# A two-layer graph and expert network on one core: reordered weight preparation, an additive triangle in the scan stage, one expert slot fewer per pass

### What does this kernel compute?

```python
x = x + L0_gnn(layernorm(x), adj)    # convolutions, exp(-distance) * adj, gated update
x = x + L0_ffn(layernorm(x))         # selective scan (Mamba2), chunks of 128
x = x + L1_gnn(layernorm(x), adj)    # normalized adjacency
x = x + L1_ffn(layernorm(x))         # 8 experts, 2 per token

# L0_ffn, the part that the change touches:
ss = cs[..., :, None] - cs[..., None, :]            # cs: running sums of dt * A
Lmat = exp(where(tril(ones((T, T))), ss, -inf))
Y_diag = einsum('bcln,bcsn,bhcls,bcshp->bclhp', Cc, Bc, Lmat, xdt)

# L1_ffn:
gates = sum over the 2 chosen experts of (prob / sum of both) * onehot
y = einsum('neh,ech->nec', silu(x @ w1.T) * (x @ w3.T), w2)
out = einsum('ne,nec->nc', gates, y)
```

### What does the change do?

Six parts:

- Start: the identity matrix is no longer loaded in a block of its own ahead of the first phase, but behind the first tokens. The high and low parts of the late weights (conv2, its tap sums, w_hh, w_ih) are made inside the first step rather than ahead of it, on POOL, ACT and DVE.
- Scan: instead of four minimum operations of 128x512 for each step and a product with a 0/1 mask, a triangle with -1e30 in it is added to the running sums in two operations of 128x1024. The masked copy Gm is gone; W is the product of the exponentials and the B-C products as they stand in PSUM.
- Scan, order on PE: the transposes into p_xh, which share their PSUM banks with the B-C products, come behind the output products and wait for W_ready of the step before.
- Experts: 71 slots in each pass rather than 72.
- Experts: the first load of the second pass waits for the scatters of the filled slots (a count made at run time, register values, at least 64), not for those of all slots.
- The blocks of the dispatch and expert phases end without a drain of POOL.

```diff
-            sp.dma_start(vecs[:], w["gnn_vecs"]).then_inc(vecs_in, 16)
-            sp.dma_start(lr_cols[:], w["lr_const"]).then_inc(consts, 16)
...
                     hold(sp, mv_done, T * (s.t - 1))
                     sp.dma_start(X[:, bass.ts(s.t, T), :], x_dram[bass.ts(s.t, T)].rearrange("t p d -> p t d")).then_inc(x_in[s.p], 16)
+                    if isinstance(s.t, int) and s.t == 0:
+                        sp.dma_start(vecs[:], w["gnn_vecs"]).then_inc(vecs_in, 16)
+                        sp.dma_start(lr_cols[:], w["lr_const"]).then_inc(consts, 16)
+                        sp.dma_start(eye[:], w["eye"]).then_inc(eye_in, 16)
...
-            pool.wait_ge(w_in[CONV2], 16)
-            taps = stages[CONV2][:].rearrange("p (k d) -> p k d", k=TAPS)
-            sums = tap_sums[:].rearrange("p (k d) -> p k d", k=EVEN)
-            pool.tensor_tensor(sums[:, 0:ODD], taps[:, 0:2 * ODD:2], taps[:, 1:2 * ODD:2], ALU.add).then_inc(sums_ready, 1)
-            pool.tensor_copy(sums[:, ODD], taps[:, 2 * ODD]).then_inc(sums_ready, 1)
             pool.wait_ge(pad_clear, 1)
             def body(s):
                 a, b = s.back(1), s.back(2)
                 if s.live():
                     layer_norm_rstd(pool, s, mv, veps, minus_half, rstd, mv_done, veps_done, rstd_done, xn_ready)
+                if isinstance(s.t, int) and s.t == 0:
+                    pool.wait_ge(w_in[CONV2], 16)
+                    taps = stages[CONV2][:].rearrange("p (k d) -> p k d", k=TAPS)
+                    sums = tap_sums[:].rearrange("p (k d) -> p k d", k=EVEN)
+                    pool.tensor_tensor(sums[:, 0:ODD], taps[:, 0:2 * ODD:2], taps[:, 1:2 * ODD:2], ALU.add).then_inc(sums_ready, 1)
+                    pool.tensor_copy(sums[:, ODD], taps[:, 2 * ODD]).then_inc(sums_ready, 1)
...
             act.preload_act_table(ACT.Exp)
-            for k, (dst, src) in enumerate(weights):
+            def high_part(k):
                 act.wait_ge(w_in[k], 16)
-                act.activation(dst.hi[:], stages[k][:], ACT.Copy).then_inc(w_hi, 1)
-            act.wait_ge(sums_ready, 2)
-            act.activation(conv2s.hi[:], tap_sums[:], ACT.Copy).then_inc(w_hi, 1)
-            act.wait_ge(bn_ready, 11)
-            act.wait_ge(loaded, 16)
+                act.activation(weights[k][0].hi[:], stages[k][:], ACT.Copy).then_inc(w_hi, 1)
+            for k in range(FIRST):
+                high_part(k)
...
                     act.activation(xs.hi[:, s.p], p_xT[:], ACT.Copy).then_inc(x_hi_f, 1)
                     act.activation(xf[:, s.p], p_xT[:], ACT.Copy).then_inc(x_hi_f, 1)
+                    if isinstance(s.t, int) and s.t == 0:
+                        high_part(CONV2)
...
+                    if isinstance(s.t, int) and s.t == 0:
+                        high_part(CONV2 + 1)
+                        act.wait_ge(bn_ready, 11)
...
                     for h in (h1f, h1.hi):
                         act.activation(h[:, :, :, INNER], p1, ACT.Relu, bias=scales[:, 2:3], scale=scales[:, 0:1]).then_inc(h1_hi_f, 1)
+                    if isinstance(s.t, int) and s.t == 0:
+                        act.wait_ge(sums_ready, 2)
+                        act.activation(conv2s.hi[:], tap_sums[:], ACT.Copy).then_inc(w_hi, 1)
+                        high_part(CONV2 + 2)
...
-                    dve.wait_ge(w_hi, len(weights) + 1)
-                    for dst, src in [(weights[k][0], stages[k]) for k in range(FIRST, len(weights))] + [(conv2s, tap_sums)]:
+                    for n, (dst, src) in enumerate(((conv2, stages[CONV2]), (w_hh, stages[CONV2 + 1]))):
+                        dve.wait_ge(w_hi, FIRST + n + 1)
                         dve.tensor_tensor(dst.lo[:], src[:], dst.hi[:].bitcast(F32), ALU.subtract).then_inc(w_split_rest, 1)
...
+                    if isinstance(a.t, int) and a.t == 0:
+                        dve.wait_ge(loaded, 16)
+                        dve.wait_ge(consts, 16)
+                        dve.wait_ge(bn_ready, 11)
...
+                    if isinstance(a.t, int) and a.t == 0:
+                        for n, (dst, src) in enumerate(((conv2s, tap_sums), (w_ih, stages[CONV2 + 2]))):
+                            dve.wait_ge(w_hi, FIRST + 2 + n + 1)
+                            dve.tensor_tensor(dst.lo[:], src[:], dst.hi[:].bitcast(F32), ALU.subtract).then_inc(w_split_rest, 1)
...
-            pe.wait_ge(w_split_first, FIRST)
-            pe.wait_ge(bn_ready, 11)
+            pe.wait_ge(eye_in, 16)
...
                     pe.wait_ge(x_hi_f, 2 * (s.t + 1))
+                    if isinstance(s.t, int) and s.t == 0:
+                        pe.wait_ge(w_split_first, FIRST)
...
                 if live(v):
                     dve.wait_ge(q["dec_ready"], 16 * (v + 1))
-                    dve.wait_ge(q["Gm_ready"], 2 * (v + 1))
+                    dve.wait_ge(q["G_done"], v + 1)
                     need(dve, q["Y_done"], v - 1)
                     for g in range(G):
-                        gm = Gm[:, v % 2, g].rearrange("p (a n) -> p a n", a=1).broadcast_to([P, HEADS, NB])
+                        gm = p_hG[:, g, 0:NB].rearrange("p (a n) -> p a n", a=1).broadcast_to([P, HEADS, NB])
                         dve.tensor_tensor(W[:, v % 2, g], dec[:, g], gm, ALU.mult).then_inc(q["W_ready"], 1)
+                if live(s):
+                    dve.wait_ge(cum_in[s % 2], 16 * (s // 2 + 1))
+                    rows = cum[:, s % 2].rearrange("p h (g b l) -> p h g b l", g=G, b=2)
+                    for b in range(2):
+                        out = rows[:, :, :, b] if b == 0 else late[:, s % 2]
+                        dve.tensor_tensor(out, rows[:, :, :, b], never[:].rearrange("p (a b l) -> p a b l", a=1, b=1).broadcast_to([P, HEADS, G, P]), ALU.add).then_inc(q["masked"], 1)
                 if live(d):
                     dve.wait_ge(q["xh_done"], d + 1)
                     need(dve, q["Y_done"], d - 1)
                     dt = table[:, d * T:(d + 1) * T, DT].rearrange("p t (h a) -> p t h a", a=1).broadcast_to([P, T, HEADS, HD])
                     dve.tensor_tensor(xdt[:, d % 2].rearrange("p t (h e) -> p t h e", h=HEADS), p_xh.rearrange("p t (h e) -> p t h e", h=HEADS), dt, ALU.mult).then_inc(q["xdt_ready"], 1)
                 if live(s):
-                    dve.wait_ge(cum_in[s % 2], 16 * (s // 2 + 1))
-                    for g in range(G):
-                        for b in range(2):
-                            own = table[:, s * T + 2 * g + b, NEG_CUM].rearrange("p (h a) -> p h a", a=1).broadcast_to([P, HEADS, P])
-                            l0 = g * N + b * P
-                            rows = cum[:, s % 2, :, l0:l0 + P]
-                            out = rows if b == 0 else late[:, s % 2, :, g]
-                            dve.scalar_tensor_tensor(out=out, in0=own, scalar=-1.0, in1=rows, op0=ALU.mult, op1=ALU.min).then_inc(q["clamped"], 1)
                     for tap in range(TAPS - 1):
                         shift = TAPS - 1 - tap
...
-                if live(d):
-                    dve.wait_ge(q["G_done"], d + 1)
-                    need(dve, q["W_ready"], 2 * (d - 1))
-                    for g in range(G):
-                        dve.tensor_tensor(Gm[:, d % 2, g], p_hG[:, g, 0:NB], mask[:], ALU.mult).then_inc(q["Gm_ready"], 1)
...
-                if live(d):
-                    need(pe, q["Gm_ready"], 2 * d)
-                    pe.wait_ge(q["xs_ready"], d + 1)
-                    for j in range(T):
-                        for k in range(2):
-                            last = pe.transpose(p_xh[:, j, k * P:(k + 1) * P], xs[:, d % 3, k, j * P:(j + 1) * P], eye[:])
-                    last.then_inc(q["xh_done"], 1)
...
                         for k in range(2):
                             last = pe.matmul(p_ss[:, j:j + 1], sq[:, k, j * P:(j + 1) * P], ones[:], start=k == 0, stop=k == 1)
                     last.then_inc(q["ss_done"], 1)
+                if live(d):
+                    need(pe, q["W_ready"], 2 * d)
+                    pe.wait_ge(q["xs_ready"], d + 1)
+                    for j in range(T):
+                        for k in range(2):
+                            last = pe.transpose(p_xh[:, j, k * P:(k + 1) * P], xs[:, d % 3, k, j * P:(j + 1) * P], eye[:])
+                    last.then_inc(q["xh_done"], 1)
                 if live(d):
...
-SLOTS = TOPK * PASS
+RUN = PASS - 1
+SLOTS = TOPK * RUN
...
-        block = ctx.enter_context(nc.Block())
+        block = ctx.enter_context(nc.Block(no_gpsimd_drain=True))
...
+            then(dve.tensor_copy(filled[:], ends[:, 0, EX - 1:EX]))
...
+        block = ctx.enter_context(nc.Block(no_gpsimd_drain=True))
...
+            return 0 <= t < TICKS and t % (RUN + DRAIN) < RUN
...
+            return o // RUN, o % RUN, o % XG, o // XG
+        def sends(p, slots):
+            return len(range(p, slots, XG))
...
                 if u == 0 and k:
                     sp.wait_ge(q["padded"], 16 * EX)
-                    for p in range(XG):
```

(61 more changed lines are left out.)

### Where does the old version spend its time?

One profiled execution on the slowest core, in us unless ns is written; L12 is line 12 of the kernel. 1 busy time (PEld: TensorE's weight loads), 2 busy tenths in 40 slices (PEclk: granted clock), 3 DMA queues, 4 the chain that ended last, 5 costly groups with the idle time before them and its releaser, 6 DMA issues. The chain is left out here.

```text
span 1265.5 us, 23407 instructions
## 1 busy us (share of the span) xinstructions
PE 1044.5 (83%) x6778; PEld 915.9 (72%) x6778; DVE 862.1 (68%) x2186; ACT 714.8 (56%) x1566; POOL 412.2 (33%) x415
## 2 busy tenths in 40 slices
PE   1999999999995856888997785577319999799997
PEld 1988889898884823566665574466319999699996
DVE  4576767677658538999999955799825555355553
ACT  3566565656552247888888835666215555355553
POOL 4233232323216500001000012556733444434444
PEclk9999999999995577888889877788559999899999
DMA  4121213121001022222222106553334444233331
GB/s 155 52 75 43 83 41 83 41 75 50 33 1 28 0 71 67 56 57 55 68 67 67 35 1 200 144 159 102 111 97 127 146 126 130 78 91 97 97 98 42
DMA packets 83146, 99.54 MB, mean 79 GB/s; under 512 B 9595, under 2 KB 68994, under 8 KB 82922
## 3 DMA queue, kind: packets, MB, share of 16 engines
q1 hardware_dynamic: 72778, 74.70, 21.7%
q0 software_dynamic: 8832, 21.26, 4.8%
q10 hardware_dynamic: 1440, 2.40, 0.5%
HBM read 72.70 MB, written 27.21 MB: 79 GB/s over the span
## 5 line engine op out<-in xcount | busy, mean ns | idle before, releaser
L1596 PE MATMUL e_p_y<-w,e_gT 128*128 (+1 forms) x864 | 119.8, 275 | 0.0
L862 POOL TENSOR_TENSOR m_rs<-m_ms,m_minus_half 128x4 f32<-128x4 f32 x16 | 23.2, 1450 | 295.3 <-ACT m_ms L895 295.3
L1543 DVE TENSOR_TENSOR e_g<-e_sl,e_p_h 128x342 f32<-128x342 f32 x144 | 73.6, 511 | 64.7 <-ACT e_sl L1521 58.7
L1596 PEld LDWEIGHTS e_p_y<-w,e_gT 128*128 128x128 f32 (+1 forms) x864 | 107.6, 191 | 0.4 <-issue 0.4
L87 PE MATMUL e_p_h<-w_hi,e_xT_hi 128*128 x288 | 106.0, 368 | 1.4 <-DVE e_g L1543 0.8
L1525 ACT ACTIVATE e_gT<-e_p_gx 128x384 f32<-128x384 f32 x144 | 70.7, 491 | 64.5 <-PE e_p_gx L1586 64.5
L1521 ACT ACTIVATE e_sl<-e_p_h 128x342 f32<-128x342 f32 x144 | 65.9, 457 | 70.8 <-PE e_p_h L89 70.8
L1547 DVE TENSOR_TENSOR e_xT_lo<-e_p_gx,e_xT_hi 128x128 fp32r<-128x128 f32 x144 | 42.0, 292 | 90.3 <-ACT e_xT_hi L1529 89.8
L1507 POOL DMA_INDIRECT sorted_scratch<-e_xg x72 | 70.0, 972 | 97.5 <-DVE e_xg L1553 95.9
L1505 POOL DMA_INDIRECT out<-e_xg x72 | 69.8, 970 | 90.7 <-DVE e_xg L1553 84.6
L955 DVE SCALAR_TENSOR_TENSOR m_c<-m_p_x,m_vecs,m_c 128x506 f32<-128x506 f32 (+2 forms) x144 | 95.6, 740 | 0.0
(11 more groups left out here) (357 smaller groups left out, 3380.2 us busy)
## 6 DMA issues: line engine op xcount, KB each, us to landing
e_xg<-sorted_scratch SPq DMA_DIRECT2D x144, 130.0 KB, 2.1
m_cum<-cum_scratch SPq DMA_DIRECT2D x16, 1024.0 KB
g_adjT<-in_adjT SPq DMA_DIRECT2D x16, 512.0 KB, 3.9
g_adj<-in_adj SPq DMA_DIRECT2D x16, 512.0 KB, 4.9
c_adjT<-in_adjT SPq DMA_DIRECT2D x16, 512.0 KB, 6.3
x_tokens<-in_x SPq DMA_DIRECT2D x16, 256.0 KB, 4.9
sorted_scratch<-nothing SPq DMA_DIRECT2D x2, 1040.0 KB, 9.8
sorted_scratch<-nothing SPq DMA_DIRECT2D x12, 130.0 KB, 2.4
```

Source lines behind the costliest of these rows:

```text
L1543: dve.tensor_tensor(g[:, i % D3], sl[:, i % 2], p_h3[i % 2][:, 0:HP], ALU.mult).then_inc(q["g_ready"], 1)
L1596: last = pe.matmul(p_y[d % 2][:, 0:P], gT[0:r, d % D3, k], w2k[:, bass.ts(e, P)], start=k == 0, stop=k == len(CH) - 1)
```

### How long did it take before?

| stretch, us | what runs | PE busy | DVE busy | ACT busy | POOL busy | granted clock |
|---|---|---|---|---|---|---|
| 0 to 35 | start of the graph layer | 9.63 | 14.56 | 15.01 | 15.67 | 0.90 |
| 35 to 452 | graph layer | 391.25 | 280.74 | 217.22 | 136.26 | 0.92 |
| 520 to 690 | ten steps of the scan | 149.81 | 169.31 | 142.38 | 15.11 | 0.90 |
| 1096 to 1103 | between the expert passes | 0.00 | 0.00 | 0.00 | 2.61 | 0.76 |
| 1103 to 1107 | second pass begins | 2.70 | 0.58 | 1.01 | 0.00 | 0.50 |

### What happened to the run time?

The kernel now needs 1.7% less time.

The changed kernel takes 1245.43 us (median; 1244.09 to 1249.54) against 1268.19 us before: a ratio of 0.9825 (95% interval 0.9804 to 0.9847), or 22.2 us by the ratio (19.4 to 24.9 us). The profiled execution of the changed kernel took 1249.54 us, the longest of its runs, and its span is 1247.8 us, so the two traces differ by 17.7 us, less than the 22.8 us between the medians.

The account below looks back on a forecast made before the run. Time was taken as a sum over phases, with DVE setting the scan step of 17.0 us. Gains of 6.5 + 9.5 + 4 + 3.5 + 3 = 26.5 us off 1268.8 gave about 1242 us, between 1231 and 1256.

Parts of the forecast that it names:

- the drains: Ends of the dispatch and expert phases: two drains of POOL, perhaps 1.5 us each, 3 us together.
- the scan: Scan steps: 1.4 us less DVE work each, not all showing; step 17.0 to about 16.4 us, 9.5 us in 16 steps.
- the start: Start: first step begins some 7 us earlier, with part of the weight work then inside it; 6.5 us gained.
- The experts: Expert passes: two fewer slots save 4 us, and PE's wait for a load between passes shrinks about 3.5 us.
- The slow case: Scan: shared PSUM banks chain PE's and DVE's work, steps lengthen to 19 us, total 1284 us; chance of slower 0.04.

### Why the total came out near the forecast although its parts did not

The forecast was 26.5 us of gain, 1242 us; 22.2 us came, 1245.4 us. The direction was right and the time lies in the range. But three of the four terms were mis-sized: the drains brought 5.1 us more than forecast, the scan 5.2 us less and the start 4.5 us less. The experts, about right, brought 1.1 us more. That these cancel to within some 4 us is luck.

**The main cause of the gain is at the ends of the last two phases and in the expert passes, not in the scan.** With nothing but the two drains of POOL taken out, the kernel was 8.1 us faster; with nothing but the slots and the early second pass, 8.6 us. That is three quarters of the gain. With the scan part alone it was 4.3 us, with the start part alone 2.0 us.

**Drains: forecast 3 us, measured 8.1.** The forecast saw 8 us between the end of the last scatter of the dispatch (930.79 us, 0.97 us long) and the next instruction (939.79 us), and gave the drain a fifth of it. A scatter lands some 2.1 us after its issue, and behind it a barrier is needed anyhow; without the drain the whole gap is 3.6 us from issue to the next instruction. So over half of the 9.0 us, 5.4, was the drain, and 3.4 of the 6.8 us at the end. The trace of the kernel before held a hint: the short phase ahead of the scan also ends with a drain, but without a scatter ahead of it, and there only 3.6 us lie between the issue of its stores (443.05 us) and the next instruction (446.68 us). The forecast did not look there. It is a hint only, because no run took that drain out.

**Experts: forecast 7.5 us, measured 8.6 (7.5 in the trace).** Right in kind and size. Two slots of 2.05 us, and 2.94 us less of PE's wait between the passes where 3.5 were forecast: 69 slots were filled, not some 68. The last 0.5 us of the trace was not taken apart.

**Scan: forecast 9.5 us, measured 4.3, and 0.5 in the profiled execution.** The forecast put the step at 17.0 us before and 16.4 us after, 0.6 us in each of 16 steps. Three steps of its reasoning failed.

The first is the step before. It came from taking the stretch from 520 to 690 us as ten steps; the steps there were 17.30 us, with DVE busy all the time.

The second is what the change takes off DVE. Summing the durations of single instructions gave 1.4 us. These durations overlap a little (two products of 549 ns each take 1.01 us together), and DVE's work in a step went from 17.3 to 16.2 us (159.4 us in a stretch of 9.8 steps), so 1.1 us.

The third, which cost the most, is the limit behind DVE, put at 16.4 us. It is 16.8 us, and it is ACT. The forecast named ACT's work and its wait for the sums of squares, and took neither as a limit. It could not have added its two figures, 14.2 and 2.55 us, for that: over a whole stretch the work and the waits of any engine make up the stretch. What counts is the part of the wait that cannot shrink. ACT makes silu of z, PE then sums the squares in a PSUM bank that waits for that silu, and ACT needs those sums for its next operation, so ACT stands still meanwhile. When PE's clock was held at 0.99 by filling its wait with three idle products, ACT worked for 14.65 us of each step and waited 2.1 us for the sums, and the steps stood at 16.8 us; when the squares were then moved from ACT to POOL, they went to 16.2 to 16.6 us and DVE was full again.

The last 0.3 us of a regular step, 17.1 instead of 16.8 us, is the clock, which the forecast did not price. With the transposes behind the output products, PE has nothing left to do between them and the B-C products, which wait until DVE has made xdt from the transposes: 1.5 us in each step, 15.0 us in ten. The granted clock fell from 0.90 to 0.83 there, and products that DVE needs next ran in part at 1.2 GHz: PE's busy time rose by 4.6 us in 170 us for about the same work. The Trainium skill says in "TensorE: Matmul & The Clock Gate", section "Loop structure matters more than you think", that whether matmuls stay at the high clock is decided by the loop nest; the trace agrees, 0.83 with the wait and 0.99 with it filled. Why the clock was 0.90 before is not shown: PE then waited just as long, 15.1 us in the same stretch, but ahead of the products with the input weights. The Trainium skill's page "Perfetto Trace Analysis", section "Identifying the Most-Contended Engine", advises to optimize first the engine with the highest occupancy. That was DVE with 99.6%, and the trace agrees that it was the place to start; but ACT, busy for 84%, stood only 0.5 us of a step behind it.

From 17.3 to 17.1 us in each of 16 steps is some 3.5 us, an estimate from these traces that lies inside the interval of the measured 4.3 us (2.8 to 5.7). The traces show almost none of it because of one place: with the scan part, alone or in the whole change, DVE waited 1.6 us for a load of the running sums in one step, and this step and the two behind it took 3.2 us more than regular ones. The triangle is now added ahead of xdt, so these loads are needed sooner; the kernel before waits for the first of them only. That this load is what lengthened the three steps is read from the order of the waits and was not tried.

What stays open: in both cases the profiled execution was the longest of its kernel (1270.11 us against a median of 1264.76, 1249.54 against 1245.43). Whether the other executions escape this late load was not seen.

**Start: forecast 6.5 us, measured 2.0.** That the first normalization would move was right: it came 8.3 us earlier and the transposes 6.3 us. The step that failed is that nearly all of this would reach the end of the first step. The gain was given back in three places. DVE's order has the statistics of the second step ahead of the low part of x, and those waited 3.7 us for the second load: 4.0 us left. The Trainium skill, in "SBUF — State Buffer", section "SBUF: two separate sides", says that certain operations of DVE and any of POOL's lock a shared pair of ports against each other; the four normalizations of 3.13 us instead of 1.12 beside the tap sums would fit that, but no run here separated it, and the wait for the load covered it. The low and high parts of the late weights now stand inside the step: 2.7 us left at the distance products. And the first convolutions met a PE at half clock, behind 6.0 us without work, until 35.3 us, later than before (34.7): 1.25 us left at the second step. The forecast took 0.5 us off for the weight work and nothing for the load and the clock.

**The slow case,** steps of 19 us by the chain over the shared PSUM banks, did not come. DVE's waits on that chain are 4.0 and 3.2 us in ten steps.

### What carries over to other kernels?

Before shortening the busiest engine of a loop, add for each other engine its work and that part of its waits that cannot shrink because it is a round trip through a third engine; here an engine that was busy for 84% stood only 0.5 us of 17.3 behind one at 99%. Count the steps in a stretch before dividing by them. Price the end of a phase from a trace of its own, because two POOL drains behind indirect DMAs cost more here (8.1 us together) than the removal of 1.1 us of DVE work from each of 16 steps gave (4.3 us). A head start is worth only what reaches the first saturated stretch: follow it instruction by instruction, with the next load in each engine's order and the clock at which it arrives.

### What did the runs show of the hardware that was not expected?

- More PE work made the kernel no slower: three products of 128x512 in each step raised the clock of the stretch from 0.83 to 0.99, and the median went from 1264.8 to 1261.1 us.
- With a wait of 1.5 us in each step of 17 us PE's granted clock was 0.83, and with that wait filled 0.99. With another order of nearly the same work, and as much waiting at another place, it was 0.90.
- DVE multiplied 128x1536 elements in 1747 ns with one input read from PSUM and in 1751 ns with both in SBUF.
- The squares of 128x1024 elements took 1.92 us as a product on POOL and 1.04 us on ACT, and DVE showed no slower operations beside them (the triangle 1222 and 1218 ns).
- In the execution with the start part alone the clock column reads 1.00 from 30 to 34 us, though its products of 128x256 last 0.41 us, as they do at 0.50 in the traces of the kernel before and of the whole change. The length of one matmul was the safer sign here.
